# Edge features written into the row buffers ahead of adding gathers, four heads of v scaled in one VectorE operation, and static gather loops

## The edit

In `attend_edges` there are three row buffers instead of two. ScalarE copies the edge product from PSUM into both halves of a row buffer (`fill`), and each gather then adds the fetched row to what lies there (`compute_op=ALU.add`); VectorE's addition is gone. All four heads of v are scaled by one VectorE operation over 17x128 elements; before, VectorE scaled one head and ScalarE three. All loops of this stage are unrolled, so indices and `keep` are read in place and their copies fall away. ScalarE also maps the segment borders turn by turn, which VectorE did once at the start. In `gat_edges` and `route_and_hide` only GpSimd's part changes: the loop is unrolled, and the gathers read the indices in place, with no copy.

```diff
@@ -943,14 +942,13 @@
...
-            with pool.Fori(0, turns) as i:
-                for h in range(2):
-                    gate(pool, done[h], i + 1, passed)
-                    pool.tensor_copy(ix[h][:], g.src[:, bass.ds((i * 2 + h) * BC, BC)]).then_inc(ixd, 1)
-                    gate(pool, ixd, i * 2 + h + 1, passed)
-                    for k in range(BC):
-                        pool.indirect_dma_start(zg[h][:, k, :], None, ztable,
-                                                bass.IndirectOffsetOnAxis(ap=ix[h][:, k:k + 1], axis=0)).then_inc(z_got[h], 16)
+            for t in range(2 * turns):
+                h = t % 2
+                pool.wait_ge(done[h], t // 2 + 1)
+                for k in range(BC):
+                    col = t * BC + k
+                    pool.indirect_dma_start(zg[h][:, k, :], None, ztable,
+                                            bass.IndirectOffsetOnAxis(ap=g.src[:, col:col + 1], axis=0)).then_inc(z_got[h], 16)
...
-VH = 1
+VH = 4
...
-    turns = C // BC // 2
+    T = C // BC
+    KV = 3
+    AHEAD = KV - 1
...
-    kv = [s.sb(f"kv{h}", [P, BC, KW]) for h in range(2)]
+    kv = [s.sb(f"kv{k}", [P, BC, KW]) for k in range(KV)]
...
     ob = [s.sb(f"ob{h}", [P, BC, W]) for h in range(2)]
-    ix = [s.sb(f"ix{h}", [P, BC], U32) for h in range(2)]
...
-            with pool.Fori(0, turns) as i:
-                for h in range(2):
-                    gate(pool, done[h], i + 1, passed)
-                    pool.tensor_copy(ix[h][:], g.src[:, bass.ds((i * 2 + h) * BC, BC)]).then_inc(ixd, 1)
-                    gate(pool, ixd, i * 2 + h + 1, passed)
-                    for k in range(BC):
-                        pool.indirect_dma_start(kv[h][:, k, 0:2 * MSG], None, kvtable,
-                                                bass.IndirectOffsetOnAxis(ap=ix[h][:, k:k + 1], axis=0)).then_inc(got[h], 16)
-            for h in range(2):
-                pool.wait_ge(got[h], 16 * BC * turns)
+            for t in range(T):
+                pool.wait_ge(filled, (t + 1) * NG)
+                for k in range(BC):
+                    col = t * BC + k
+                    pool.indirect_dma_start(kv[t % KV][:, k, 0:2 * MSG], None, kvtable,
+                                            bass.IndirectOffsetOnAxis(ap=g.src[:, col:col + 1], axis=0),
+                                            compute_op=ALU.add).then_inc(got[t % KV], 16)
+            for k in range(KV):
+                pool.wait_ge(got[k], 16 * BC * ((T - k + KV - 1) // KV))
...
-            def scale(i, h):
-
-                act.wait_ge(weighed[h], i + 2)
-                act.wait_ge(e_read, i * (2 * NG) + (h + 2) * NG)
-                for k in range(BC):
-                    for a in range(VH, HEADS):
-                        vv = kv[h][:, k, MSG + a * OUTC:MSG + (a + 1) * OUTC]
-                        ins = act.activation(vv, vv, ACT.Copy, scale=kv[h][:, k, 2 * MSG + a:2 * MSG + a + 1])
-                    ins.then_inc(scaled[h], 1)
...
+            def fill(t):
+                if t >= KV:
+                    act.wait_ge(done, t - KV + 1)
+                for gi, cs in enumerate(groups):
+                    act.wait_ge(e_ready, t * NG + gi + 1)
+                    to = kv[t % KV][:, cs[0]:cs[0] + len(cs), 0:2 * MSG].rearrange("p c (z m) -> p c z m", z=2)
+                    e = pe_[gi][:, 0:len(cs) * P].rearrange("p (c o m) -> p c o m", o=1, m=P).to_broadcast([P, len(cs), 2, P])
+                    act.activation(to, e, ACT.Copy).then_inc(filled, 1)
+
+            def map_segments(t):
+                if t >= 2:
+                    act.wait_ge(scored, t - 1)
+                cs = reset[:, cols(t)].rearrange("p (o c) -> p o c", o=1)
+                act.activation(fresh[t % 2][:, :, 1:], cs.to_broadcast([P, HEADS, BC]), ACT.Copy).then_inc(mapped, 1)
+                act.activation(until[t % 2][:, :, 1:BC], cs[:, :, 1:].to_broadcast([P, HEADS, BC - 1]),
+                               ACT.Copy).then_inc(mapped, 1)
...
+            def weigh(t):
+                act.wait_ge(scored, t + 1)
...
+            act.wait_ge(cleared, 1)
+            for t in range(2):
+                map_segments(t)
+            for t in range(AHEAD):
+                for gi in range(NG):
+                    copy(t * NG + gi)
+                fill(t)
+            for gi in range(NG):
+                copy(AHEAD * NG + gi)
+            for t in range(T):
+                if t + AHEAD < T:
+                    fill(t + AHEAD)
+                weigh(t)
+                if t + 2 < T:
+                    map_segments(t + 2)
+                ahead = t + AHEAD + 1
+                if ahead < T:
+                    for gi in range(NG):
+                        copy(ahead * NG + gi)
...
-                for gi, cols in enumerate(groups):
-                    n = h * NG + gi
-                    nc_ = len(cols)
-                    part = kv[h][:, cols[0]:cols[0] + nc_, 0:2 * MSG].rearrange("p c (z m) -> p c z m", z=2)
-                    e = pe_[gi][:, 0:nc_ * P].rearrange("p (c o m) -> p c o m", o=1, m=P).to_broadcast([P, nc_, 2, P])
-                    v.wait_ge(e_ready, i * (2 * NG) + (n + 3))
-                    v.tensor_tensor(part, part, e, ALU.add).then_inc(e_read, 1)
-                v.wait_ge(e_read, i * (2 * NG) + (h + 2) * NG)
-                ln.link(v.tensor_tensor(kv[h][:, :, 0:MSG], qd[h][:], kv[h][:, :, 0:MSG], ALU.mult))
-                v.sem_inc(q_used[h], 1)
...
+            def score(t):
+                h = t % 2
+                keys = kv[t % KV][:, :, 0:MSG]
+                v.wait_ge(got[t % KV], 16 * BC * (t // KV + 1))
+                ln.settle()
+                ln.link(v.tensor_tensor(keys, qd[h][:], keys, ALU.mult))
...
-                for a in range(VH):
-                    vv = kv[h][:, :, MSG + a * OUTC:MSG + (a + 1) * OUTC]
-                    ln.mark(v.tensor_tensor(vv, vv, kv[h][:, :, 2 * MSG + a:2 * MSG + a + 1].to_broadcast([P, BC, OUTC]), ALU.mult))
+                vv = kv[t % KV][:, :, MSG:MSG + VH * OUTC].rearrange("p c (h d) -> p c h d", h=VH)
+                ww = kv[t % KV][:, :, 2 * MSG:2 * MSG + VH].rearrange("p c (h o) -> p c h o", o=1)
+                ln.mark(v.tensor_tensor(vv, vv, ww.to_broadcast([P, BC, VH, OUTC]), ALU.mult))
...
-                        ins = v.scalar_tensor_tensor(out=to, in0=before, scalar=kc[h][:, k:k + 1], in1=add,
+                        col = t * BC + k
+                        ins = v.scalar_tensor_tensor(out=to, in0=before, scalar=keep[:, col:col + 1], in1=add,
...
-                        ln.mark(carry_query(1 - h, k))
+                        if k == 1:
+                            v.sem_inc(q_used, 1)
+                        ln.mark(carry_query(t + 1, k))
...
@@ -1949,20 +1942,13 @@
...
-            def gather(i, t0):
-                t, k = i * 3 + t0, t0
-                gate(pool, done, t + 1, passed)
-                pool.tensor_copy(ix[k][:], src[:, bass.ds(t * BC2, BC2)]).then_inc(ixd, 1)
-                gate(pool, ixd, t + 1, passed)
+            for t in range(steps):
+                k = t % 3
+                pool.wait_ge(done, t + 1)
                 for c in range(BC2):
+                    col = t * BC2 + c
                     pool.indirect_dma_start(ge[k][:, c, :], None, table,
-                                            bass.IndirectOffsetOnAxis(ap=ix[k][:, c:c + 1], axis=0)).then_inc(got[k], 16)
-
-            with pool.Fori(0, turns) as i:
-                for t0 in range(3):
-                    gather(i, t0)
-            gather(turns, 0)
-            gather(turns, 1)
+                                            bass.IndirectOffsetOnAxis(ap=src[:, col:col + 1], axis=0)).then_inc(got[k], 16)
```

More of the change, by code:

```diff
@@ L1521, in attend_edges @@
     dc = s.sb("dc", [P, S])
-    fresh = s.sb("fresh", [P, C // BC, HEADS, B1])
-    until = s.sb("until", [P, C // BC, HEADS, B1])
+    fresh = [s.sb(f"fresh{h}", [P, HEADS, B1]) for h in range(2)]
+    until = [s.sb(f"until{h}", [P, HEADS, B1]) for h in range(2)]
     pt = [s.ps(f"pt{h}") for h in range(2)]
     pe_ = [s.ps(f"pe{k}") for k in range(NG)]
[L1528 to L1533, removed]
+    got = [s.gather_sem(f"got{k}") for k in range(KV)]
+    ea_got, q_got, stored = (s.sems(x) for x in ("ea_got", "q_got", "stored"))
+    scored, weighed, done, ea_used, q_used, cleared, mapped = (s.sem(x) for x in (
+        "scored", "weighed", "done", "ea_used", "q_used", "cleared", "mapped"))
+    turned, copied, e_ready, filled, dve, lastd = (s.sem(x) for x in (
+        "turned", "copied", "e_ready", "filled", "dve", "lastd"))
     rows = g.edge64.rearrange("(p c) d -> p c d", p=P)
@@ L1539, in _ @@
         def _(sp):
[L1540 to L1549, removed]
@@ L1551, in _, with load_edges @@
-            for h in range(2):
-                sp.sem_inc(stored[h], 16)
-                load(0, h)
-            with sp.Fori(0, turns - 1) as i:
-                for h in range(2):
-                    load(i + 1, h)
```

(167 more changed lines are left out.)

22 lines of the change are left out of this document (10 added, 12 removed).

## The computation

```python
e = (ee @ We.T).reshape(-1, HEADS, OUTC)             # per edge, HEADS = 4, OUTC = 32
kj = k[src] + e
alpha = jnp.einsum('ehc,ehc->eh', q[dst], kj) * scale
amax = jax.ops.segment_max(alpha, dst, num_segments=n)
expa = jnp.exp(alpha - amax[dst])
asum = jax.ops.segment_sum(expa, dst, num_segments=n)
alpha = expa / (asum[dst] + 1e-16)
msg = (v[src] + e) * alpha[..., None]
out = jax.ops.segment_sum(msg, dst, num_segments=n)
```

## Where the time went without the edit

| | |
|---|---|
| time, median of 3 runs | 5650.83 us (5648.24 to 5651.38) |
| the profiled execution | 5646.48 us, span 5644.8 us |
| busy share: PE, DVE, ACT, POOL | 39%, 58%, 28%, 53% |
| `gat_edges`, 230 to 1290 us: DVE, POOL busy; DMA share | 717.63, 766.97 us; 0.80 |
| `attend_edges`, 2226 to 3454 us: PE, DVE, ACT, POOL busy | 616.56, 1055.10, 665.51, 827.83 us |
| the same stretch: DMA share, GB/s | 0.57, 190 |
| the same stretch, queue q0 (GpSimd's gathers): MB, share of 16 engines | 102.55, 27.0% |
| the same stretch, queue q1 (plain loads and stores): MB, share | 130.13, 29.5% |
| `route_and_hide`, 3990 to 5310 us: PE, DVE, ACT, POOL busy | 792.86, 350.89, 280.26, 955.92 us |

### One profiled run, no edit

The page is one execution under the profiler, slowest core; times in us unless marked ns, Lnnn a source line. Parts: engine busy times, 40 slices in busy tenths (PEclk is TensorE's granted clock), DMA queues, the critical chain, the costliest instruction groups (busy, mean ns, idle before and its releaser), DMA issues. The chain is left out here.

```text
span 5644.8 us, 51557 instructions
## 1 busy us (share of the span) xinstructions
PE 2188.8 (39%) x8512; PEld 1622.2 (29%) x8512; DVE 3263.2 (58%) x9684; ACT 1565.5 (28%) x4608; POOL 3004.3 (53%) x3137
## 2 busy tenths in 40 slices
PE   0400000002318987445455452310566656566400
PEld 0300000001216763333333331110445544445300
DVE  4467677776893236888888886784322222222217
ACT  1133333332003321555555552102122212122100
POOL 3477777775000005666666664103477777777750
PEclk9855555556659998555555555655578877778755
DMA  2478887784008004555555552001311211111115
GB/s 78 99 266 299 300 293 290 291 301 156 22 8 367 0 12 138 196 192 195 191 194 198 187 196 73 16 0 37 59 36 40 42 35 38 40 38 40 35 49 194
DMA packets 248172, 739.70 MB, mean 131 GB/s; under 512 B 85474, under 2 KB 140556, under 8 KB 218412
## 3 DMA queue, kind: packets, MB, share of 16 engines
q1 hardware_dynamic: 111596, 487.98, 23.5%
q0 software_dynamic: 121760, 237.55, 15.8%
q10 hardware_dynamic: 14752, 13.51, 0.8%
HBM read 459.94 MB, written 278.91 MB: 131 GB/s over the span
## 5 line engine op out<-in xcount | busy, mean ns | idle before, releaser
L1958 POOL DMA_INDIRECT x1l_ge<-rtable,x1l_ix x1024 | 976.5, 954 | 328.4 <-issue 302.0
L1571 POOL DMA_INDIRECT g1e_kv<-kvtable,g1e_ix x782 | 819.0, 1047 | 261.4 <-issue 224.2
L952 POOL DMA_INDIRECT g0e_zg<-ztable,g0e_ix x782 | 769.1, 983 | 262.7 <-issue 225.8
L1593 PE MATMUL g1e_pe<-g_wedge,g1e_eat 64*128 64x128 f32 x1564 | 417.1, 441 | 588.0 <-ACT g1e_eat L1610 582.7
L1593 PEld LDWEIGHTS g1e_pe<-g_wedge,g1e_eat 64*128 64x128 f32 x1564 | 349.5, 323 | 685.0 <-ACT g1e_eat L1610 679.2
L1624 ACT ACTIVATE g1e_kv<-g1e_kv 128x32 f32<-128x32 f32 x2346 | 501.7, 307 | 4.9
L761 PE MATMUL car_pr<-car_diag,g_ones 128*128 128x128 f32 x24 | 9.5, 501 | 1227.0 <-DVE car_diag L716 1227.0
L2099 PE MATMUL x1l_ph<-x1l_xt,x1r_w 128*128 128x320 f32 x1280 | 383.9, 460 | 248.3 <-ACT x1l_ht L2143 247.7
L999 DVE SCALAR_TENSOR_TENSOR g0e_ob<-g0e_ob,g0e_wd,g0e_zg 128x256 f32<-128x256 f32 x782 | 380.8, 487 | 71.3 <-ACT g0e_zg L1022 12.7
L2109 PE MATMUL x1l_py<-x1r_w,x1l_ht 128*128 128x256 f32 x1600 | 366.2, 390 | 25.4 <-DVE x1l_yb L2015 25.4
L618 POOL DMA_INDIRECT qfirst<-g1p_q,qs_ai x50 | 49.1, 982 | 602.8 <-DVE qkv_out L1782 601.6
(11 more groups left out here) (439 smaller groups left out, 5084.7 us busy)
## 6 DMA issues: line engine op xcount, KB each, us to landing
gat_sums<-g0e_ob SPq DMA_DIRECT2D x46, 2193.0 KB, 8.3
g0e_ea<-in_edge_attr SPq DMA_DIRECT2D x46, 2176.0 KB, 13.9
msg_sums<-g1e_ob SPq DMA_DIRECT2D x46, 1156.0 KB, 4.2
qfirst<-f_zero SPq DMA_DIRECT2D x46, 1088.0 KB, 27.0
g1e_qd<-qfirst SPq DMA_DIRECT2D x46, 1088.0 KB
expert_outputs<-x1l_yb SPq DMA_DIRECT2D x40, 640.0 KB, 3.0
x1g_y<-expert_outputs SPq DMA_DIRECT2D x10, 2560.0 KB
g1e_ea<-in_edge_attr SPq DMA_DIRECT2D x46, 544.0 KB
```

Of the source, the lines that this page charges most:

```text
L952: pool.indirect_dma_start(zg[h][:, k, :], None, ztable, bass.IndirectOffsetOnAxis(ap=ix[h][:, k:k + 1], axis=0)).then_inc(z_got[h], 16)
L1571: pool.indirect_dma_start(kv[h][:, k, 0:2 * MSG], None, kvtable, bass.IndirectOffsetOnAxis(ap=ix[h][:, k:k + 1], axis=0)).then_inc(got[h], 16)
L1593: ins = pe.matmul(pe_[gi][:, z * P:(z + 1) * P], eat[n % 2][:, z * P:(z + 1) * P], wedge[:], start=True, stop=True)
L1958: pool.indirect_dma_start(ge[k][:, c, :], None, table, bass.IndirectOffsetOnAxis(ap=ix[k][:, c:c + 1], axis=0)).then_inc(got[k], 16)
```

## Expected

GpSimd was to become the limit in `attend_edges` at 23.9 us a turn, saving 106 us in 46 turns; with the index copies 163 us together, giving 5488 us. With 12 us left for start and longer gathers: 5500 us, range 5465 to 5650.

## Measured

Change in run time: +10.1%.

| | before | after |
|---|---|---|
| time, median | 5651.10 us (5648.24 to 5653.43, 4 runs) | 6218.84 us (6217.68 to 6219.7, 4 runs) |
| ratio, 95% interval | | 1.1005 (1.0986 to 1.1024) |
| span of the profiled execution | 5644.8 us | 6216.9 us |
| first and last gather of `attend_edges` start | 2226.2, 3424.5 us | 2237.8, 4028.9 us |
| first and last gather of `gat_edges` start | 267.9, 1308.0 us | 271.1, 1295.6 us |

The change made the kernel 10% slower. The two stages in which only the index copy went away are shorter: their gathers span 15.6 us less in `gat_edges` (1040.1 to 1024.5) and 22.3 us less in `route_and_hide` (1310.0 to 1287.7). All of the loss is in `attend_edges`, whose gathers span 1791.1 us instead of 1198.3.

A forecast was written before the change was run, and what follows sets the result against it.

The forecast's parts named there:

- VectorE's turn in the attention stage falls to some 20.8 us and GpSimd becomes the limit: In `attend_edges`: VectorE loses the addition and its wait, 7.1 us of a 26.2 us turn, and gains about 1.7 us.
- A gather still costs 0.95 us and its gap 0.30 us, 22.9 us a turn with the stretched ones: In `attend_edges`: GpSimd's turn is 17.8 us of gathers and 17 gaps of 0.30 us, 22.9 us.
- The longer scaling stretches one more gather by 1.0 us: In `attend_edges`: scaling all of v stretches a second gather, as the 2.42 us product does; 1.0 us added, 23.9 us a turn.
- 12 us for a slower start and longer gathers: Allowance of 12 us on the forecast time, as first gathers wait for filled buffers, and for longer gathers.
- The third buffer and the fills on ScalarE stay hidden: In `attend_edges`: the third row buffer and ScalarE's fills were expected to stay hidden; no time was added for them.
- 34 us from the index copies of the first gather stage, 23 us from those of the last: Without index copies GpSimd's wait shrinks to the usual gap: 34 us saved in `gat_edges`, 23 us in `route_and_hide`.
- The way to the other side, a dearer gather: In `attend_edges`: an adding gather costs 0.3 us more, 235 us over 782 gathers, about 5735 us; slower by over 0.2%: 0.26.

## Review

### Why the prediction was wrong

The prediction was 5500 us, 2.7% faster, in a range from 5465 to 5650 us; the kernel took 6218.84 us, 10% slower. Two things made it slow. The adding gather costs GpSimd 1.55 us instead of 0.95 us: with gathers that overwrite the rows and leave the edge product out, and nothing else changed, the kernel took 5848.51 us, 370 us less. And VectorE's sums, once they follow each other without a gap, hold up one gather a turn until they end: with gaps put between them the kernel took 6002.69 us, 216 us less, and with three heads scaled by ScalarE again, which brings the gaps back too, 5936.80 us, 282 us less. With overwriting gathers and ScalarE's scaling together it took 5559.81 us, 88 us less than before the change (5647.97 us beside it).

- *VectorE's turn in the attention stage falls to some 20.8 us and GpSimd becomes the limit.* Right in kind. VectorE then waited 21 us a turn of 39.1 us, on average, for gathered rows. Its own part of a turn was 18.1 us, less than forecast, in part because the sums and carried queries of a turn took 8.8 us instead of 10.2, as they no longer waited for ScalarE.
- *A gather still costs 0.95 us and its gap 0.30 us, 22.9 us a turn with the stretched ones.* This step failed, and it is the main one. The price of a plain gather was carried over to an adding one; no row of before had an adding gather. The shortest of all 782 took 1541 ns, where the shortest plain one took 942. The added 0.60 us times 17 is 10.3 us a turn, 470 us in 46 turns; 370 to 377 us is what taking the addition away returned, since other waits then filled a part (with VectorE still scaling all heads, stretched gathers cost 9.7 us a turn instead of 7.5). That the price is GpSimd's own work is shown as far as this: it stayed at 1550 ns when each row had half the bytes, it fell to 949 ns when only the addition went, with fills and buffers unchanged, and the second gather of the stage, with only one gather ahead of it after a pause of 30 us, already took 1.55 us, so it is no full queue. What GpSimd does in that time no profile shows. "DMA: Bandwidth & Descriptors" in the Trainium skill, section "SWDGE vs HWDGE vs iDMA", says that software on GpSimd builds a pair of descriptors, one to read the source and one to write the destination, for a DMA issued there. A third one, to read the destination, would fit the ratio 1.55 to 0.95, but that is my reading and not tested.
- *The longer scaling stretches one more gather by 1.0 us.* Right for that operation: the gather beside it took 3.05 us, 1.5 us over the usual one. Missed was what the move does to the sums behind it. Before, each sum waited for ScalarE's scaled column, so pairs of operations came every 0.63 us with gaps of 0.02 us in between. With v scaled in one go they overlap, one starting every 0.27 us and lasting 0.35 us, and one gather a turn took 6.84 us, up to 1.7 us after the last sum. This term was forecast as 1.0 us a turn; stretched gathers cost 7.45 us a turn on average instead of the 1.72 us they cost before, so what was forecast as 1.0 us measured 5.7 us. It is shown by two runs from two sides: with each operation made to wait for the one before, 0.39 us apart, the long gather was gone and the kernel took 6002.69 us, 216 us less, though VectorE's sums got slower; with the query load moved behind the sums it stayed at 6.58 us and the time was 6209.18 us, in one run. Open is why the gather before the long one, which starts 1.48 us into the same overlapping operations, takes only 1.61 us, in all 45 turns. "SBUF — State Buffer" in the Trainium skill, section "Who interferes with whom", says that a VectorE instruction with two inputs in SBUF contends with a GpSimd instruction that reads SBUF, as its second input comes through the shared read interface. The trace agrees, with the gather that reads its indices as the victim (3.05 us beside an operation of 2.42 us). Beside VectorE operations with at most one input in SBUF, the gathers of before kept their length: 0.94 to 0.99 us beside an addition that read PSUM, 0.94 to 0.95 us beside the reduction. That page also infers that `tensor_tensor` takes only the read interface, while descriptor generation needs the write interface; here a `tensor_tensor` did stretch the gather, and the measurement decides. That it is the reading of the indices that is held is my reading and not tested.
- *12 us for a slower start and longer gathers.* Mis-sized. From the first VectorE operation of the stage to the first running sum it took 70.5 us instead of 41.5 (2210.96 to 2281.5, against 2222.6 to 2264.1), 29 us more. The first gather starts 23 us later in it (26.9 us after that operation instead of 3.6), as it waits for the first fill.
- *The third buffer and the fills on ScalarE stay hidden.* Right but for that start: GpSimd waited for a fill once, 30.4 us. With overwriting gathers and ScalarE's scaling together, where gathers were faster and ScalarE fuller, it waited 106.5 us for fills.
- *34 us from the index copies of the first gather stage, 23 us from those of the last.* In the last stage the gathers span 22.3 us less, close to the forecast. In the first they span 15.6 us less: GpSimd now waits for VectorE's last sum in 20 of 46 turns, 21.4 us in all, where it waited 0.3 us before. That stage was nearer to VectorE's pace than its row showed.
- *The way to the other side, a dearer gather.* It was named, with 0.3 us a gather and 5735 us, and given one chance in four. That GpSimd takes longer for an adding gather was right, the size was half the true one, and the second cause, which stood in the prediction only as a stretch of 1 us, came on top. The range ended at 5650 us, below the named case.

### What to carry to other kernels

Where one engine waits little for another (2.4 us of a turn of 26.2 us here), taking work off the slower one gains at most that much, and anything the change adds to the other counts in full: before handing an addition to the gathers, time one adding gather by itself. While GpSimd issues gathers back to back, look not only at VectorE's busy time but at its gaps: a run of operations on two SBUF tensors that overlap can hold a gather up to its end, and spacing them by 0.12 us each made this kernel 216 us faster. A price that no row of the profile shows belongs in the range.

### What the hardware showed that I had not expected

- An indirect gather of 128 rows costs GpSimd 0.94 to 0.95 us, whether a row has 20 numbers or 258; with an addition it costs 1.54 to 1.55 us, with 128 numbers a row as with 256.
- The DMA engines were not the limit with the addition either. The queue of the gathers rose from 27.0% to 39.7% of 16 engines' time in this stage, for the same 102.55 MB, in a longer stretch (1829 us here, 1228 us before). The packets rose from 37536 to 112608, 48 to 144 a gather.
- VectorE held a gather for 5.3 us (6.4 us with overwriting gathers) though none of its operations then lasted over 0.35 us; gaps of 0.04 us were enough to let it go on. Yet gathers that began up to 2.13 us after the first of these operations passed; those that began at 2.26 us or later were held.
